# A cross-attention kernel's beginning rebuilt: weight scale from a bound, four row slots, maxima over partitions on TensorE, large loads on 128 partitions

## The chip, the cores and the metric

The kernel runs on one core of a Trainium2 chip. The metric is device time in microseconds (us) of one execution; shorter is better. The profile is one execution recorded by the hardware profiler. Its engines are TensorE (PE; its weight loads are PEld), VectorE (DVE), ScalarE (ACT), GpSimd (POOL) and SyncE (SP), whose queue issues the DMAs here.

## The reference

Cross attention without a softmax over keys, and then one dense layer picked out of eight. Inputs are x (32 batches of 100 rows, 512 wide) and ctx (32 batches of 722 rows, 512 wide).

```python
def proj(t):                       # 8 heads of 128
    return layer_norm(t, ln_g, ln_b) @ w_in.T
f_q, f_k, f_v = proj(layernorm(x)), proj(ctx), proj(ctx)
cosine = (f_q . f_k) / (|f_q| |f_k|)
# q_ratio, k_ratio: per row, from the variance of f_q, f_k
# decorr_scale: per head, from the correlations f_q^T f_q without their diagonal
# cw, vw, ww: per head, a small network on the means of f_q and f_k, softmax
mixed = cw * cosine + vw * cosine * decorr_scale + ww * q_ratio x k_ratio
x = x + concat_heads(mixed @ f_v) @ w_out.T + b_out
idx = argmax(log_softmax(logits) + gumbel(u))
x = x + layernorm(x) @ W[idx] + b[idx]
```

## The kernel before

Products of fp32 operands are made of three fp16 matmuls: each operand is split into a high and a low half, and `split_product` (lines 226 to 228) adds high by high, high by low and low by high. For that the projection weight, times the gain `ln_g`, is scaled by a power of two, taken from its largest absolute value, so that the fp16 range holds it.

**The beginning.** SP loads the gain, four blocks of `w_in` of 512 KB, the first two row tiles of x, small weights and `w_out`. POOL multiplies each head's weight by the gain (line 692). ACT takes the last column off the others and copies the folded bias (made by DVE, line 1589) into the last column. PE turns the weight, 32 transposes in fp32 (line 918), into seven banks and, for the eighth chunk, one that must be emptied first. DVE takes the largest value of each head (lines 1608 and 1613), POOL the largest over the partitions (`partition_all_reduce`, line 694), DVE makes the power of two of it (lines 171 to 174), and then ACT (line 1224) writes the high and DVE (line 1565) the low halves of the eight chunks. After the all-reduce POOL does, for the first two row tiles, the running sum of rows (`query_sum_rows`, line 582) and then the low half (`query_low`, line 587). SP meanwhile waits for the index of the picked layer and loads that layer, two of its five loads on 127 partitions (lines 492 and 496), ahead of the third row tile of x (line 510) and of the first transposes (lines 503 and 505).

**The query steps.** 25 tiles of 128 rows of x. Of tile i, normalised, split and turned by DMA, PE makes two projections, (i, 0) and (i, 1), of 12 matmuls and four heads each. In step i PE does (i, 0), the correlations of tile i-2, the four fp32 transposes of tile i-1's first half (`query_turn_hat`, line 789), (i, 1), and the transposes of the second half. The transposes wait for DVE's `query_hats` (line 1426), which needs the norms of tile i-1; DVE and ACT make these out of statistics of both projections (i-1, 0) and (i-1, 1). Within a step ACT and DVE go in a fixed, written order. The 32 transposes of `w_out` (line 927) stand between (0, 0) and (1, 0), the picked layer's work in steps 0 to 5: POOL takes its last row off (line 665), DVE its maxima (line 1571), POOL their largest over partitions (line 712), ACT its high halves (lines 1234 and 1237), POOL its low ones (line 670).

**The keys and the end.** 182 tiles of keys follow, three batches to 17 tiles of which the last has 118 rows, and two single batches whose last tiles have 82; six slots, `cin`, hold them as they land. Then come the per-head weights and 25 output steps. All orders are written by hand; semaphores alone couple the engines.

## Time and profile before

| | |
|---|---|
| time, median of 3 runs | 1713.95 us (1713.65 to 1717.39) |
| the profiled execution: its own time | 1715.39 us |
| its span | 1713.7 us, mean granted TensorE clock 0.987 |
| busy in the span | PE 1643.8 us (96%), DVE 1348.5 (79%), POOL 1240.2 (72%), ACT 1104.5 (64%) |

The span is the time from the first to the last instruction; the execution's own time has 1.7 us more around it. Matmuls are pipelined and their ends are modelled, so a busy PE is not a PE at its peak. A time such as 45.9 is counted from the span's start.

### The profile page before, as it was taken

What the parts mean: (1) busy time and instruction counts of PE and PEld (TensorE: products, weight loads), DVE (VectorE), ACT (ScalarE), POOL (GpSimd) and SP (SyncE); (2) the same over time, 40 slices, a digit from 0 to 9 for tenths busy, and PEclk for the clock granted to TensorE, in tenths of its full rate; (3) what the DMA queues carried; (4) which work ended last, traced back from release to release, by engine and by line L of the source; (5) the groups of instructions that cost most, each with busy time, mean ns of one, the idle gap of its engine ahead of it and who ended that gap; (6) DMA issues with size and microseconds to landing.
All of it is one profiled execution on the core that took longest, in us unless ns stands there. A gap on an engine that the chain in (4) does not pass through costs nothing.

```text
span 1713.7 us, 37725 instructions
## 1 busy us (share of the span) xinstructions
PE 1643.8 (96%) x10766; PEld 935.9 (55%) x10766; DVE 1348.5 (79%) x5368; ACT 1104.5 (64%) x3204; POOL 1240.2 (72%) x3145
## 2 busy tenths in 40 slices
PE   2879999999999999999999999999999999999998
PEld 1445555555555655555555555555565565544444
DVE  6557778788888888888888888888888888676665
ACT  4566665677777767767677777777767776343332
POOL 4455547888888888888888888888888888522221
PEclk7889999999999999999999999999999999999999
DMA  6223323333333434333333343333333332033333
GB/s 171 66 50 75 76 62 84 71 81 81 78 84 78 78 81 78 85 78 79 83 78 81 80 81 78 78 81 81 82 78 83 75 79 65 18 91 95 97 98 89
DMA packets 291892, 137.37 MB, mean 80 GB/s; under 512 B 255371, under 2 KB 256294, under 8 KB 291685
## 3 DMA queue, kind: packets, MB, share of 16 engines
q1 hardware_dynamic: 287936, 128.14, 33.2%
q10 hardware_dynamic: 3748, 6.82, 1.1%
q8 instruction: 87, 1.43, 0.3%
q14 instruction: 121, 0.98, 0.2%
HBM read 67.12 MB, written 6.55 MB: 43 GB/s over the span
## 4 chain that ended last, share of the span: by engine, by line
PE 85%; DVE 4%; POOL 4%; issue 4%; ACT 1%; DMA 1%; SPq 1%; POOLq 0%; DVEq 0%; ACTq 0%
PE bank L226 21%; PE bank L227 21%; PE bank L228 21%; PE bank L849 5%; PE bank L851 5%; PE bank L876 3%; PE bank L865 1%; PE bank L789 1%; PE bank L892 1%; PE bank L899 1%; PE bank L893 1%; DVE scratch L1484 1%; DMA scratch<-scratch 1%; POOL scratch L635 1%; PE bank L802 0%
## 5 line engine op out<-in xcount | busy, mean ns | idle before, releaser
L226 PE MATMUL bank<-wh,scratch 128*128 128x512 f16 (+2 forms) x1856 | 705.9, 380 | 15.5 <-DMA scratch<-scratch 12.6
L227 PE MATMUL bank<-wl,scratch 128*128 128x512 f16 (+2 forms) x1856 | 705.7, 380 | 0.0
L228 PE MATMUL bank<-wh,scratch 128*128 128x512 f16 (+2 forms) x1856 | 705.6, 380 | 0.0
L1162 ACT ACTIVATE scratch<-bank,rc 128x128 f16<-128x128 f32 (+2 forms) x1456 | 396.2, 383 | 63.4 <-DVE rc L1476 44.7
L1484 DVE SCALAR_TENSOR_TENSOR scratch<-bank,rc,scratch 128x128 f16<-128x128 f32 (+2 forms) x1456 | 390.9, 342 | 55.2 <-ACT scratch L1162 55.2
L635 POOL TENSOR_TENSOR scratch<-scratch,cf 128x512 f16<-128x512 f16 (+1 forms) x364 | 374.5, 1048 | 11.9 <-ACT scratch L1162 9.0
L240 DVE BATCH_NORM_STATS2 hb<-bank 128x6 f32<-128x128 f32 (+1 forms) x1656 | 347.4, 278 | 34.4 <-PE bank L228 33.6
L228 PEld LDWEIGHTS bank<-wh,scratch 128*128 128x128 f16 (+2 forms) x1856 | 185.2, 100 | 217.3 <-issue 2.7
L226 PEld LDWEIGHTS bank<-wh,scratch 128*128 128x128 f16 (+2 forms) x1856 | 186.6, 101 | 193.9 <-DMA scratch<-scratch 17.1
L227 PEld LDWEIGHTS bank<-wl,scratch 128*128 128x128 f16 (+2 forms) x1856 | 185.2, 100 | 174.0 <-issue 3.2
L605 POOL TENSOR_TENSOR scratch<-xh,scratch 128x512 f16<-128x512 f32 (+1 forms) x182 | 210.5, 1156 | 12.7 <-ACT scratch L1136 12.7
L849 PE MATMUL bank<-scratch 128*128 128x132 f16 (+3 forms) x1616 | 205.2, 220 | 4.2 <-POOL scratch L627 3.7
L851 PE MATMUL bank<-scratch 128*128 128x130 f16 (+3 forms) x1616 | 204.9, 220 | 0.0
L849 PEld LDWEIGHTS bank<-scratch 128*128 128x128 f16 (+3 forms) x1616 | 157.1, 97 | 29.9 <-issue 10.6
L851 PEld LDWEIGHTS bank<-scratch 128*128 128x128 f16 (+3 forms) x1616 | 156.7, 97 | 19.9 <-issue 0.3
L1127 ACT ACTIVATE xh<-scratch,aff 128x511 f32<-128x511 f32 (+1 forms) x182 | 156.9, 862 | 0.5 <-DVE aff L1455 0.5
L1141 ACT ACTIVATE hb<-hb 128x16 f32<-128x16 f32 (+1 forms) x182 | 40.6, 223 | 164.7 <-DVE hb L240 164.5
L1442 DVE BATCH_NORM_STATS2 bst<-scratch 128x6 f32<-128x512 f32 (+1 forms) x182 | 120.9, 664 | 16.2 <-DMA scratch<-in_ctx_dram 16.2
L650 POOL TENSOR_TENSOR scratch<-scratch 128x512 f32<-128x512 f32 x25 | 31.7, 1267 | 125.3 <-DMA scratch<-in_x_dram 125.3
L1136 ACT ACTIVATE scratch<-xh 128x512 f16<-128x512 f32 (+1 forms) x182 | 114.8, 631 | 5.8
L1183 ACT ACTIVATE qu<-bank 128x400 f32<-128x400 f32 x64 | 32.3, 504 | 102.0 <-PE bank L876 102.0
L1471 DVE TENSOR_REDUCE ss<-hb 128x8 f32<-128x32 f32 (+1 forms) x182 | 33.8, 186 | 68.8 <-ACT hb L1141 68.8
(261 smaller groups left out, 2257.6 us busy)
## 6 DMA issues: line engine op xcount, KB each, us to landing
scratch<-in_ctx_dram SPq DMA_DIRECT2D x170, 256.0 KB
scratch<-in_x_dram SPq DMA_DIRECT2D x50, 256.0 KB, 2.9
scratch<-scratch SPq DMA_TRANSPOSE x462, 2.4
out_dram<-scratch ACTq DMA_DIRECT2D x25, 256.0 KB, 2.6
scratch<-in_ctx_dram SPq DMA_DIRECT2D x10, 236.0 KB
qu<-in_L_xattn_w_in_dram SPq DMA_DIRECT2D x4, 512.0 KB, 7.7
qu<-in_L_xattn_w_out_dram SPq DMA_DIRECT2D x1, 2048.0 KB, 11.1
qu<-in_L_ffn_W_dram SPq DMA_DIRECT2D x1, 768.0 KB
```

Of the source, the lines that this page charges most:

```text
L226: nc.tensor.matmul(bank[0:n, :], hi, w_hi, start=start, stop=False, skip_group_check=True)
L227: nc.tensor.matmul(bank[0:n, :], hi, w_lo, start=False, stop=False, skip_group_check=True)
L228: return nc.tensor.matmul(bank[0:n, :], lo, w_hi, start=False, stop=stop, skip_group_check=True)
L240: last = nc.vector.bn_stats(hb[0:n, par, half * HH + k, :], bank[0:n, k * D:k * D + D])
L605: nc.gpsimd.tensor_tensor(xhl[0:n, k, :], xh[0:n, k, :], xhh[0:n, k, :], ALU.subtract).then_inc(k_lo, 1)
L635: nc.gpsimd.tensor_tensor(kq[0:n, k, hs, :], kh[0:n, k, hs, 2:RC], col(HALF, n).unsqueeze(2).to_broadcast([n, HH, D]), ALU.mult).then_inc( ...
L849: nc.tensor.matmul(bank[:, at + 2:at + MC], kq[0:hi, k, h, :], moving[:, 2:MC], start=(first and h % MB == 0), stop=False, skip_group_chec ...
L851: last = nc.tensor.matmul(bank[:, at:at + RC], kl[0:hi, k, h, :], moving[:, 0:RC], start=False, stop=end, skip_group_check=True)
L1127: nc.scalar.activation(xh[0:n, k, 0:DIM - 1], cin[0:n, T % CB, 0:DIM - 1], ACT.Identity, bias=aff[0:n, k, 1:2], scale=aff[0:n, k, 0:1]).th ...
L1162: last = nc.scalar.activation(kh[0:n, k, h, 2:RC], bank[0:n, n_h * D:n_h * D + D], ACT.Copy, scale=rc[0:n, k, h:h + 1])
L1442: nc.vector.bn_stats(bst[0:n, k, :], cin[0:n, T % CB, :]).then_inc(x_bn, 1)
L1484: last = nc.vector.scalar_tensor_tensor(out=kl[0:n, k, h, :], in0=bank[0:n, n_h * D:n_h * D + D], scalar=rc[0:n, k, h:h + 1], in1=kh[0:n, ...
```

## The change

- **Weight scale.** The power of two no longer comes from the largest product of weight and gain, but from a bound: the largest raw weight, times the larger of the largest gain and a multiple of the largest bias. DVE reduces each raw block as it lands (`w_top`). The largest over partitions is made by a transpose on PE (`turn_tops`), a reduction of one row by DVE, and a product with a column of ones on PE (`spread_top`). Both all-reduces of the beginning go; two others, after the keys, stay. The bias enters scaled by 1/64, and the constant column of the normalised rows is 64 times larger until the keys are done (a wait is added to `out_normalise`).
- **Order.** POOL's low half comes ahead of the row sum. `fold_bias` writes straight into the last column; the weight chunks that don't hold that column are turned without waiting for it. The eighth chunk has bank 0. The choice of the layer is moved behind the last `weights_low`.
- **Rows of x.** Four slots in place of two, the last two lying over two slots of `cin`; tiles 1 to 3 are loaded up front, behind the weight.
- **The picked layer.** Loaded in query step 2 by one load of 128 partitions, one broadcast of its last row and, once these rows have landed, the bias row. Its work is spread out: one chunk a step on POOL (steps 3 to 6), DVE (4 to 7), ACT (12 to 15) and POOL (13 to 16); its maxima go over the partitions on PE in steps 10 and 11.
- **`w_out`.** Four transposes at the end of each of the steps 2 to 9, and ACT's copy of them (`out_weights`) in the steps 3 to 10.
- **Keys.** Every tile but the last is loaded as 128 rows.

```diff
-                    if n in (1, 2):
-                        sp.dma_start(xin[:, n - 1, :], xf[rows(n - 1), :]).then_inc(q_ld[n - 1], 16)
+                    for i in ((0,), (), (), (1, 2, 3))[n]:
+                        sp.dma_start(xin[:, i, :], xf[rows(i), :]).then_inc(q_ld[i], 16)
...
-                sp.dma_start(f_raw[0:P - 1, CH - 1, :], f_rows[0:P - 1, CH - 1, :]).then_inc(ld_f, 16)
...
-                sp.dma_start(f_last3[0:P - 1, :], f_last_row.partition_broadcast(P - 1)).then_inc(ld_f, 16)
...
+                def load_routed():
+                    sp.wait_ge(route_idx, 1)
...
+                    sp.dma_start(f_raw[:, :, :], f_rows).then_inc(ld_f, 16)
+                    sp.dma_start(f_last, f_last_row.partition_broadcast(P)).then_inc(ld_last, 16)
...
                 def query_step(i, k):
-                    if i >= 2:
-                        sp.wait_ge(q_xhat, i - 1)
-                        sp.dma_start(xin[:, k, :], xf[rows(i), :]).then_inc(q_ld[k], 16)
-                        query_turn(i - 2, k)
+                    if has(i + 2):
+                        query_turn(i, k)
+                    if has(i + XR):
+                        sp.wait_ge(q_xhat, i + 1)
+                        sp.dma_start(xin[:, i % XR, :], xf[rows(i + XR), :]).then_inc(q_ld[i % XR], 16)
+                    if i == 2:
+                        routed.append(load_routed())
+                    if i == 3:
+                        load_routed_bias(routed[0])
...
+                    if T < XR - 2:
+                        sp.wait_ge(q_xhat, QT - 2 + T)
                     wait(sp, k_xhat, T - CB + 1)
+                    n = min(P, NB * NK - row)
...
POOL
                     pool.tensor_tensor(w_g[:, h, :], w_raw[:, h, :], g_bc, ALU.mult).then_inc(w_gain, 1)
-                pool.wait_ge(w_max, 1)
-                pool.partition_all_reduce(col(WMAX), col(WMAXP), P, RMAX).then_inc(w_all, 1)
-                for i in range(2):
-                    query_sum_rows(i, i)
-                    query_low(i, i)
+                    if h == H - 3:
+                        query_low(0, 0)
+                        query_sum_rows(0, 0)
+                query_low(1, 1)
+                pool.wait_ge(w_bias, H)
+                query_sum_rows(1, 1)
...
PE
+                turn_tops(w_max, col(WMAXP), w_tops)
+                turn_weights(0, range(CH - 1))
+                spread_top(w_bound, cf[0:1, WTOP:WTOP + 1], w_all)
+                turn_weights(0, (CH - 1,))
+                turn_weights(1, range(CH - 1))
+                pe.wait_ge(w_power, 1)
+                turn_weights(1, (CH - 1,))
                 query_proj(0, 0, 0)
...
                 query_proj(0, 0, 1)
...
+                    if i == 1:
+                        turn_small_weights()
+                    if 2 <= i < 2 + H:
+                        turn_out_weights(i - 2)
+                    if i == 10:
+                        pe.wait_ge(ot_act, H)
+                        turn_tops(f_max, col(FMAXP), f_tops)
+                    if i == 11:
+                        spread_top(f_bound, cf[0:1, FTOP:FTOP + 1], f_all)
...
ACT
+                less_last(0)
+                less_last(1)
+                query_deviation(0, 0)
+                less_last(2)
+                query_normalise(0, 0)
+                query_high(0, 0)
+                less_last(3)
+                less_last(4)
+                act.wait_ge(w_power, 4)
+                for n in range(CH - 1):
+                    weights_high(n)
+                less_last(5)
...
+                    if 3 <= i < 3 + H:
+                        out_weights(i - 3)
...
-                    if i == 4:
-                        routed_high(range(CH // 2))
-                    if i == 5:
-                        routed_high(range(CH // 2, CH))
+                    if 12 <= i < 12 + CH:
+                        routed_high((i - 12,))
...
DVE
+                for n in range(WP2):
+                    dve.wait_ge(ld_w[n], 16)
+                    last = v.tensor_reduce(w_top[:, n:n + 1], w_raw[:, 2 * n:2 * n + 2, :], AX.XY, ALU.max, apply_absolute_value=True)
+                    if n == 1:
+                        query_moments(0, 0)
+                link(last)
+                v.tensor_reduce(col(WMAXP), w_top, AX.X, ALU.max).then_inc(w_max, 1)
+                query_affine(0, 0)
...
+                link(v.tensor_reduce(cf[0:1, GMAX:GMAX + 1], g_bc[0:1, :], AX.X, ALU.max, apply_absolute_value=True))
+                link(v.tensor_reduce(cf[0:1, BMAX:BMAX + 1], b_bc[0:1, :], AX.X, ALU.max, apply_absolute_value=True))
+                link(v.tensor_scalar(cf[0:1, BMAX:BMAX + 1], cf[0:1, BMAX:BMAX + 1], DIM / XB / 2.0, None, ALU.mult))
+                link(v.tensor_tensor(cf[0:1, GMAX:GMAX + 1], cf[0:1, GMAX:GMAX + 1], cf[0:1, BMAX:BMAX + 1], ALU.max))
+                dve.wait_ge(w_tops, 1)
+                link(v.tensor_reduce(cf[0:1, TMP:TMP + 1], TOPS, AX.X, ALU.max))
+                v.tensor_tensor(cf[0:1, WTOP:WTOP + 1], cf[0:1, GMAX:GMAX + 1], cf[0:1, TMP:TMP + 1], ALU.mult).then_inc(w_bound, 1)
+                fold_bias(0)
+                dve.wait_ge(w_all, 1)
+                power_of_two(v, chain(dve, w_power), col(WMAX), col(WP), col(WS), 1.0, TOP)
+                for h in range(1, HH):
                     fold_bias(h)
+                query_moments(1, 1)
+                for n in range(CH):
+                    weights_low(n)
+                    if n == 1:
+                        query_affine(1, 1)
+                query_moments(2, 0)
                 for h in range(HH, H):
                     fold_bias(h)
...
+                query_affine(2, 0)
+                for n in range(CH, 2 * CH):
+                    weights_low(n)
```

## Rows read from the trace of the kernel before

**Rows 1.** Windows by stage: stretch, length, each engine's busy, PEclk, DMA share, GB/s.

```profile
core 0 of [0], span 1713.7 us
...
0.00:45.90 45.90, 8.95 (x33) 6.19 (x33) 28.32 (x66) 21.09 (x47) 19.56 (x29) 0.73 0.66 169
45.90:51.00 5.10, 5.10 (x13) 1.87 (x14) 0.00 (x0) 0.00 (x0) 0.00 (x0) 0.50 0.23 50
51.00:62.30 11.30, 10.25 (x65) 6.73 (x64) 5.48 (x23) 8.90 (x20) 6.71 (x6) 0.96 0.30 54
62.30:122.00 59.70, 47.33 (x292) 26.86 (x290) 36.74 (x131) 34.66 (x75) 31.75 (x73) 0.91 0.22 54
242.70:360.00 117.30, 109.53 (x734) 60.66 (x733) 94.11 (x397) 76.53 (x234) 92.31 (x238) 1.00 0.32 71
360.00:1470.00 1110.00, 1109.50 (x7650) 651.68 (x7647) 934.73 (x4075) 790.35 (x2485) 962.13 (x2552) 1.00 0.35 79
```

**Rows 2.** What PE waited for, 45.9 to 122 us: total, times, longest.

```profile
PE bank L789 <- DVE scratch L1426: 13.4, 6, 6.6
```

**Rows 3.** The chain that ended last, 28 to 46 us: start, length, what.

```profile
28.17 0.38 POOL cf L694
...
28.63 9.36 issue
...
40.32 1.25 POOL acc_q L582
```

**Rows 4.** Timeline of SP's queue: start, length of the issue, what.

```profile
4.25 0.59 SPq L476 DMA_DIRECT2D qu<-in_L_xattn_w_in_dram  x1
...
25.26 9.70 SPq L510 DMA_DIRECT2D scratch<-in_x_dram  x1
```

**Rows 5.** DMA issues of 38 to 42 us: count, us to landing.

```profile
scratch<-scratch SPq DMA_TRANSPOSE x1, 5.5
```

**Rows 6.** DMA issues of the whole span: count, KB each, median us to landing.

```profile
scratch<-scratch SPq DMA_TRANSPOSE x462, 2.4
...
qu<-in_L_xattn_w_in_dram SPq DMA_DIRECT2D x4, 512.0 KB, 7.7
```

**Rows 7.** DVE by line, 0 to 45.9 us: count, busy us, mean ns, idle before.

```profile
L1589 DVE CUSTOM_DVE_ANT_0 qu<-qu 128x512 f32<-128x512 f32 x8 | 10.1, 1260 | 3.4 <-DMA qu<-in_L_xattn_w_in_dram 3.3
L1565 DVE SCALAR_TENSOR_TENSOR wl<-bank,cf,wh 128x512 f16<-128x512 f32 x8 | 5.5, 745 | 0.1
L1608 DVE TENSOR_REDUCE qu<-qu 128x1 f32<-128x512 f32 x4 | 2.7, 669 | 0.1
...
L1596 DVE TENSOR_SCALAR qu<-qu 1x8 f32<-1x8 f32 x1 | 1.1, 1104 | 0.0
...
L171 DVE TENSOR_SCALAR cf<-cf 128x1 f32<-128x1 f32 x1 | 0.2, 154 | 0.6 <-POOL cf L694 0.6
```

**Rows 8.** Timeline of PE: start, us, instruction (the first of its block), idle before.

```profile
45.90 0.61 PE L226 MATMUL bank<-wh,scratch 128*128 128x512 f16 x1 [11.76 <-DMA scratch<-scratch]
...
62.27 0.38 PE L226 MATMUL bank<-wh,scratch 128*128 128x512 f16 x1
...
103.04 0.48 PE L789 MATMUL bank<-ident,scratch 128*128 128x128 f32 x1 [2.21 <-DVE scratch L1426]
...
157.29 0.38 PE L226 MATMUL bank<-wh,scratch 128*128 128x512 f16 x1
...
163.92 0.66 PE L789 MATMUL bank<-ident,scratch 128*128 128x128 f32 x4
164.41 0.38 PE L226 MATMUL bank<-wh,scratch 128*128 128x512 f16 x1
...
242.75 0.38 PE L226 MATMUL bank<-wh,scratch 128*128 128x512 f16 x1
```

**Rows 9.** Timeline of DVE about 163 us, the same columns.

```profile
163.21 1.25 DVE L1426 TENSOR_TENSOR scratch<-bank,rc 128x512 f32<-128x512 f32 x2
```

**Rows 10.** Timeline of ACT about 98 us, the same columns.

```profile
97.87 1.32 ACT L1234 ACTIVATE qu<-qu,cf 128x512 f32<-128x512 f32 x2
```

More of the change, by code:

```diff
@@ L189, in build @@
         assert CH == HH and HD == 2 * DIM and NR - HD >= 3 * DIM
-        ld_route, ld_wo, ld_f, ld_g, ld_b, ld_small, ld_zero = (sem(f"ld_{n}") for n in ("route", "wo", "f", "g", "b", "small", "zero"))
-        WP2 = H // 2
+        ld_route, ld_wo, ld_f, ld_g, ld_b, ld_small, ld_last = (sem(f"ld_{n}") for n in ("route", "wo", "f", "g", "b", "small", "last"))
         ld_w = [sem(f"ld_w{n}") for n in range(WP2)]
@@ L310, in build @@
         assert cv.at == at_free
-        q_ld = [sem("q_ld0"), sem("q_ld1")]
+        q_ld = [sem(f"q_ld{n}") for n in range(XR)]
         q_th = [sem("q_th0"), sem("q_th1")]
@@ L908, in out_turn_ratios, with turn_weights @@
                     last.then_inc(z_t, 1)
-                def turn_weights(n):
-                    half, c = n // CH, n % CH
-                    if n == 7:
-                        pe.wait_ge(wt_lo, 4)
+                def turn_weights(half, chunks):
                     for k in range(HH):
-                        if c == 0:
-                            pe.wait_ge(w_sub, half * HH + k + 1)
-                        last = nc.tensor.transpose(W_BANKS[n][:, k * P:k * P + P], w_g[:, half * HH + k, c * P:c * P + P], ident[:, :])
-                    last.then_inc(wt_pe, 1)
+                        if CH - 1 in chunks:
+                            pe.wait_ge(w_bias, half * HH + k + 1)
+                        pe.wait_ge(w_sub, half * HH + k + 1)
+                        for c in chunks:
+                            last = nc.tensor.transpose(W_BANKS[half * CH + c][:, k * P:k * P + P], w_g[:, half * HH + k, c * P:c * P + P],
+                                                       ident[:, :])
+                            if k == HH - 1:
+                                last.then_inc(wt_pe, 1)
@@ new lines, in turn_tops, with spread_top, turn_small_weights @@
+                def turn_tops(ready, tops, done):
+                    pe.wait_ge(ready, 1)
+                    nc.tensor.transpose(TOPS, tops, ident[:, :]).then_inc(done, 1)
+                def spread_top(ready, top, done):
+                    pe.wait_ge(ready, 1)
+                    nc.tensor.matmul(TOP, ones[0:1, :], top, start=True, stop=True, skip_group_check=True).then_inc(done, 1)
+                def turn_small_weights():
+                    pe.wait_ge(wt_lo, 2 * CH)
+                    pe.wait_ge(ld_small, 96)
+                    for c in range(2):
+                        nc.tensor.transpose(banks[0][:, c * P:c * P + P], w1_raw[:, c * P:c * P + P], ident[:, :])
+                    nc.tensor.transpose(banks[0][:, 2 * P:2 * P + 3], w2_raw[0:3, :], ident[0:3, 0:3]).then_inc(small_pe, 1)
@@ L1251, in _, with less_last @@
                 link(nc.scalar.activation(r_g, r_g, ACT.Ln, scale=-1.0))
-                for h in range(H):
+                def less_last(h):
                     act.wait_ge(w_gain, h + 1)
@@ L1267, in _ @@
+                for n in range(CH - 1):
+                    weights_high(n)
+                less_last(5)
+                query_deviation(1, 1)
+                weights_high(CH - 1)
+                less_last(6)
                 query_normalise(1, 1)
                 query_high(1, 1)
[L1269 to L1270 removed]
+                less_last(7)
+                query_deviation(2, 0)
+                for n in range(CH, 2 * CH - 1):
                     weights_high(n)
+                query_normalise(2, 0)
@@ L1583, in _ @@
                 link(v.tensor_scalar(r_sc, logits_t, r_m, None, ALU.subtract))
-                dve.wait_ge(ld_b, 16)
-                def fold_bias(h):
-                    dve.wait_ge(ld_w[h // 2], 16)
-                    v.tensor_tensor_reduce(out=junk, in0=w_raw[:, h, :], in1=b_bc, scale=1.0, scalar=0.0,
-                                           op0=ALU.mult, op1=ALU.add, accum_out=bias_col[:, h:h + 1]).then_inc(w_bias, 1)
-                    dve.wait_ge(w_bias, h + 1)
-                for h in range(HH):
-                    fold_bias(h)
@@ L1624, in _ @@
                 alpha(v.tensor_scalar(col(C_DENQ), col(C_NUM), 0.5 / QR_SCALE, None, ALU.mult))
-                for n in range(8):
-                    weights_low(n)
-                query_moments(2, 0)
+                dve.wait_ge(route_act, 4)
+                link(v.tensor_scalar(r_sc, r_sc, r_ls, None, ALU.subtract))
+                link(v.tensor_tensor(r_sc, r_sc, r_g, ALU.subtract))
+                link(v.max(r_top, r_sc))
+                v.max_index(r_idx, r_top, r_sc).then_inc(route_idx, 1)
                 def query_step(i, k):
```

195 lines of the change are left out of this document (80 added, 115 removed).

## The prediction

> **What bounds the kernel now.** I read the windows by stage first. PE is packed from 62.3 us on except in three places; over the keys it is busy 1109.5 of 1110 us [rows 1]. So the end comes when PE's work ends, and only PE's idle time or slow clock can be won. The change touches the stretch to 122 us: PE is busy 8.95 us of the first 45.9, and 47.3 of the 59.7 from 62.3 on. The five microseconds at 45.9 ran at a granted clock of 0.50, the lower of PE's two levels (1.2 GHz against 2.4) [rows 1].
>
> The timeline of PE gives three marks: the first projection (0, 0) starts at 45.90, the projection (1, 1) at 62.27, the last, (24, 1), at 242.75 [rows 8]. What holds each back:
>
> - *To 45.90.* PE waited 11.76 us for a turned tile [rows 8]. The chain tells why [rows 3]: the all-reduce takes 0.38 us and then POOL starts nothing for 9.36; its two first steps (row sum 1.25, low half) follow, and only then does SP turn the low half. That transpose took 5.5 us to land, where the median is 2.4 [rows 5, 6]. SP itself had been held for 9.70 us in issuing a load of x behind the loads on 127 partitions [rows 4].
> - *62.27 to 242.75.* 180.5 us for 23 steps. A steady step takes 7.12 (157.29 to 164.41) [rows 8], so 23 take 163.8 and 16.7 are lost. PE's waits for DVE's `query_hats` are 13.4 in six times [rows 2]; one of these, about 1.0, lies before 62.27, so 12.4 are gaps and 4.3 are left, which I put down to the lower clock, whose mean was 0.91 in that stretch [rows 1]. The longest gap, 6.6, is step 4's all-reduce of the picked layer. Two of 2.2 are the steps in which ACT writes that layer's high halves [rows 8, 10].
> - *A steady step has no slack.* DVE's pair of `query_hats` starts at 163.21, so its first half ends near 163.84, and PE takes it at 163.92 [rows 8, 9]. Whatever lengthens the chain of statistics, norm and hats costs its whole length, unless PE has more to do meanwhile.
>
> **The change, part by part.**
>
> *Start of (0, 0).* The new beginning is a chain on DVE. The last weight block was issued at 4.25 us, and such a block lands in 7.7 (median) [rows 4, 6]: 11.95. The median block had less ahead of it than the last one, but one tile of x now comes behind the weight; I take 12.3. DVE reduces it: twice a 512-wide reduction of 0.67 [rows 7], 1.3, and 0.2 for the four tops: 13.9. Then x's scale (two small ops, 0.4), two one-row maxima (1.3), and five small ops at 0.15 [rows 7], 0.8, with the transpose and the product on PE (0.6 in all, as four such transposes take 0.49 [rows 8]): 17.0. A fold, 0.7 like any pass over 512 columns, and the power of two (four small ops with a wait each, 0.8): 18.5. Then three folds, two x moments (0.67 and two small ops, 1.0 each), four `weights_low` at 0.75, an affine and four folds, before the last chunk can be turned: 2.1 + 2.0 + 3.0 + 0.4 + 2.8 = 10.3, and 0.3 for the turn: 29.1.
>
> That has no collisions. A fold took 1.26 on the average, and an op on 1x8 1.10 [rows 7], while POOL multiplied the weight; alone such a small op takes 0.15. Here POOL's last two products, low halves and sums run beside the bound and the first fold. I count four collisions at 0.9, and half a microsecond for waits of ACT on the chain (x's scale must go DVE, ACT, DVE): 33.2. With none it is 29.1; with all eight folds and two small ops held for most of a POOL pass of 1.25 [rows 3], ten times 1.1, 40. I take 33.2, as the only rows with POOL beside DVE show collisions. The other 24 transposes of the weight (8.95 us of PE in all [rows 1]), ACT's high halves and POOL's products run under this chain; if they are late they push it. The four halves of x turned by DMA (2.4 us [rows 6]) are done by 22, as the low half no longer follows the row sum and an all-reduce. So (0, 0) starts 12.7 earlier (5.9 to 16.8).
>
> Here a rule speaks against the change. The rows say that the all-reduce is 0.38 us of work and 9.36 of nothing behind it [rows 3]. The Trainium skill, GPSIMD Engine Reference, section "4.1 Engine selection", sends a reduction along partitions to GpSimd. By it, the move would save 0.38 and cost 0.6 on PE; by the rows, it saves 9.7 for the same 0.6, and I go by the rows. The collisions are in it too: SBUF — State Buffer, section "SBUF: two separate sides", has DVE and GpSimd shut each other out of a shared pair of ports for a whole instruction, for DVE ops with two SBUF inputs or in a two-port mode. The fold's 1.26 agrees.
>
> *(0, 0) to (1, 1).* Before 16.4 us, with `w_out`'s 32 transposes in between. Now (0, 0) takes 5.1 at the lower clock [rows 1]; PE did little before it, as it did before 45.9. The clock rose about 6 us after the first projection's start (0.50 to 51.0, then 0.96 [rows 1]), so (0, 1) takes 2.6 to 5.1, I take 2.9. From its end to (1, 1) goes the chain of statistics and hats: a steady loop of 7.12 less a projection of 2.59 (157.29 to 159.88 at 12 matmuls), 4.5. Together 12.5: 3.9 gained (1.6 to 4.2).
>
> *(1, 1) to (24, 1).* 163.8, plus the moved work. `w_out`: four transposes at 0.49 [rows 8] at the end of eight steps, 3.9; they give the chain 0.5 more, which covers DVE's maxima (0.67, of which some 0.4 falls into a wait for ACT anyway); without that cover 2.7 more. POOL's row subtraction (1.25 a step) hides in POOL's idle time. Small weights and the two PE pieces of the maximum: 0.8. ACT's high halves: two chunks (1.32 and as much again) cost 2.21 before [rows 8, 10]; one chunk a step stands at the same place, so four times 1.1, 4.4: nothing won there. In all 172.9 against 180.5: 7.6 gained. Bounds: 11 if one chunk's delay finds slack; a loss of 1 if maxima and sums are uncovered and the clock falls twice.
>
> The new waits: SP waits for the layer's index only in step 2, with the transposes of step 3 queued behind; the index is made by 35 us, before step 2, so nothing waits. POOL's `query_sum_rows(1)` waits for all folds, and `query_low(2)` behind it; the turned tile 2 is needed only two steps later. Loading the picked layer (1.3 MB) holds step 3's transposes for some 4 us against a step of 7. ACT's `out_normalise` waits for a memset after the last key, long done.
>
> *Keys and end.* Loads of 118 rows as 128: PE was idle 0.5 of 1110 us, so 0 to 0.5. The stretch 242.7 to 360, idle 7.8, keeps its order: 0, bounds 2 either way.
>
> Sum: 12.7 + 3.9 + 7.6 = 24.2 off the execution profiled, 1715.4: 1691.2. That one lies 1.4 above the median of the three runs shown, which leaves 1689.8 against it; I say 1690.
>
> **The rivals.**
>
> *Collisions everywhere.* (0, 0) starts at 40, and 7 of the 24 are gone: 1697; with a clock that rises late, 1700. For: L1589 at 1.26 and the four 1x1 ops on the bound's way. Against: POOL has only eleven passes in that time, five of them before the bound.
>
> *More than reckoned.* Few collisions and slack for ACT's chunks: 4 and 3 more, 1683. For: the small ops that do collide can be those that wait anyway. Against: no slack at 163.9 [rows 8, 9].
>
> *Slower.* Place: the loop of a query step. Price: whatever the new order in SP, POOL and ACT adds to the chain, 23 times. It decides from 24.2 / 23 = 1.05 us a step; at 1.3 the time is 1720. For: no slack. Against: only 16 of the 23 steps get anything, and 0.5 of it is PE's.
>
> *The gap is not the all-reduce's.* POOL's 9.36 us of nothing belong to whatever comes first after a long wait, and a like gap stays in step 4. The low half of tile 0 then comes at some 27 instead of 18, its turn lands at 30, still ahead of 33; only step 4's gap of 6.6 stays: 1697. This is what GPSIMD Engine Reference of the Trainium skill, section "4.1 Engine selection", would lead one to expect, as it sends this reduction to GpSimd. For: the chain names nothing in those 9.36 us [rows 3]. Against: they stand right behind the all-reduce, and the longest of PE's six waits [rows 2] is the step with the other one.
>
> *The loads do nothing.* The transposes were late from the picked layer's loads as such, not from their 127 partitions; then step 3's wait 5 to 10 us once: 1697. For: 5.5 and 9.70 beside them. Against: 9.70 us in one issue [rows 4], behind some 0.5 MB on 127 partitions, while the 2 MB of the whole `w_in`, four such blocks, landed in 7.7 each [rows 6].
>
> **How the numbers follow.** Chances: forecast 0.66 (1685 to 1696), collisions 0.13, more 0.10, all-reduce 0.03, loads 0.04, slower or no gain 0.04. The range 1682 to 1701 takes in all but the slower one and the tails of the others. Within 0.2% (3.4 us), which is about what a measurement of this kernel can tell from no change: faster 0.95, same 0.02, slower 0.03.
>
> **What would show it.** Right: no all-reduce and no POOL gap before the keys; (0, 0) near 33, (1, 1) near 46, (24, 1) near 219; gaps of 1.1 before the hats in steps 13 to 16 and none of 6.6; the keys' 1110 us unchanged. Wrong: (0, 0) at 40 with DVE's folds at 1.3 or more; gaps in each of the steps 2 to 11; a stretch behind 242.7 that grows as the earlier one shrinks.

## The result, and the profile after

The changed kernel takes 1688.47 us (median of 4 runs, 1687.83 to 1689.73) against 1713.8 for the kernel before beside it: ratio 0.9848, 95% interval 0.9831 to 0.9866. The profiled execution took 1688.47 us, its span is 1686.7, 27.0 shorter. All lines are now those of the changed kernel: `split_product` is 228 to 230, the hats' transposes 813, `query_hats` 1469, `fold_bias` 1631, the power of two 172 to 175, POOL's weight products 717, its row sum 603, its low half 608.

Windows by stage of the changed kernel (columns as in [rows 1]):

```profile
0.00:31.74 31.74, 9.74 (x36) 6.30 (x37) 22.68 (x56) 19.52 (x39) 16.54 (x27) 0.83 0.69 215
31.74:43.04 11.30, 9.93 (x41) 4.29 (x40) 10.04 (x36) 4.83 (x10) 5.02 (x10) 0.87 0.19 49
43.04:100.00 56.96, 56.96 (x393) 34.82 (x391) 44.87 (x162) 41.30 (x95) 37.77 (x84) 1.00 0.42 94
100.00:214.56 114.56, 109.68 (x752) 65.13 (x751) 86.60 (x312) 81.38 (x178) 65.17 (x155) 1.00 0.30 71
360.00:1444.00 1084.00, 1082.54 (x7483) 636.36 (x7482) 912.57 (x3981) 768.89 (x2424) 935.66 (x2492) 1.00 0.35 79
```

From 43.04 to 100 PE is busy all the time, and 4.88 us are missing between 100 and 214.56; before, 12.4 of 59.7 us were missing in one stretch [rows 1]. PE's timeline has the three marks that [rows 8] has for before, and the waits that are left:

```profile
31.74 0.63 PE L228 MATMUL bank<-wh,scratch 128*128 128x512 f16 x1
42.55 0.66 PE L813 MATMUL bank<-ident,scratch 128*128 128x128 f32 x4 [1.37 <-DVE scratch L1469]
43.04 0.38 PE L228 MATMUL bank<-wh,scratch 128*128 128x512 f16 x1
131.98 0.66 PE L813 MATMUL bank<-ident,scratch 128*128 128x128 f32 x4 [1.22 <-DVE scratch L1469]
214.56 0.38 PE L228 MATMUL bank<-wh,scratch 128*128 128x512 f16 x1
```

(0, 0) starts at 31.74, (1, 1) at 43.04, (24, 1) at 214.56. Of the waits for the hats, [rows 2], one of 1.37 is left in step 1, one of 1.22 in each of the steps 13 to 16 (the row at 131.98 and three like it), and one of 0.61 at the keys. The view of PE's waits sums them (total, times, longest), 6.9 where the long one alone was 6.6:

```profile
PE bank L813 <- DVE scratch L1469: 6.9, 6, 1.4
```

The start itself, DVE and POOL, timeline:

```profile
16.62 0.76 DVE L1651 TENSOR_TENSOR cf<-cf 1x1 f32<-1x1 f32 x1
17.30 0.67 DVE L1631 CUSTOM_DVE_ANT_0 qu<-qu 128x512 f32<-128x512 f32 x1
17.32 1.78 POOL L603 TENSOR_TENSOR acc_q<-acc_q,xh 128x512 f32<-128x512 f32 x1
18.89 0.15 DVE L175 TENSOR_SCALAR cf<-cf 128x1 f32<-128x1 f32 x1
19.07 2.93 POOL L717 TENSOR_TENSOR qu<-qu 128x512 f32<-128x512 f32 x2
19.08 1.79 DVE L1631 CUSTOM_DVE_ANT_0 qu<-qu 128x512 f32<-128x512 f32 x1
20.91 1.63 DVE L1631 CUSTOM_DVE_ANT_0 qu<-qu 128x512 f32<-128x512 f32 x1
22.59 0.69 DVE L1631 CUSTOM_DVE_ANT_0 qu<-qu 128x512 f32<-128x512 f32 x1
30.71 0.69 DVE L1631 CUSTOM_DVE_ANT_0 qu<-qu 128x512 f32<-128x512 f32 x1
```

The bound is ready at 17.4, the power of two at 19.0, the last fold at 31.4. Two folds run beside POOL's last two products and take 1.79 and 1.63 us, the next 0.69. I took these for collisions, and two orders of POOL below put that to the test.

Not all of the gain reaches the end. The first key projection starts 28.2 us earlier (245.77 to 217.58), the span ends 27.0 earlier. The keys gain 1.5 more: one matmul of theirs stands at 1090.03 before and at 1060.35 after, 29.7 earlier, and from there to 1464.04 and 1434.36 both kernels take the same 374.01. Then 2.75 are lost in one stretch, which holds the per-head network, with the same 442 matmuls (window of before, then of after):

```profile
1464.04:1543.53 79.49, 73.06 (x442) 38.69 (x441) 51.40 (x157) 34.14 (x73) 26.05 (x50) 0.98 0.19 50
```

```profile
1434.36:1516.60 82.24, 75.29 (x442) 38.86 (x441) 51.58 (x158) 34.26 (x73) 26.43 (x51) 0.96 0.19 50
```

PE is busy 2.2 us longer at a mean granted clock of 0.96 instead of 0.98; other work is the same. In the fourteen traces of this study the stretch took 79.5 to 83.8 us, at a mean clock of 0.98 to 0.94; the kernel before has the shortest, and the rest show no order that an edit explains. So totals are uncertain by a few microseconds, and the marks tell the edits apart better.

### The profile page after: what moved, and what is told of

Its sections match the earlier page's. It is cut to its first block, busy times and chain, and to the rows that moved or that the text cites. A ratio compares the mean times of both kernels' runs of the same rounds, so it can differ in the third digit from the quotient of the medians.

```text
span 1686.7 us, 37741 instructions
## 1 busy us (share of the span) xinstructions
PE 1639.7 (97%) x10772; PEld 934.1 (55%) x10772; DVE 1346.7 (80%) x5371; ACT 1100.5 (65%) x3196; POOL 1234.6 (73%) x3144
## 4 chain that ended last, share of the span: by engine, by line
PE 88%; DVE 4%; POOL 3%; ACT 2%; issue 1%; DMA 1%; SPq 1%; POOLq 0%; ACTq 0%; DVEq 0%
PE bank L228 22%; PE bank L229 22%; PE bank L230 22%; PE bank L873 5%; PE bank L875 5%; PE bank L900 3%; PE bank L889 2%; PE bank L813 1%; PE bank L923 1%; PE bank L916 1%; PE bank L917 1%; DVE scratch L1527 1%; POOL scratch L656 1%; PE bank L826 1%; PE bank L825 1%
## 5 line engine op out<-in xcount | busy, mean ns | idle before, releaser
L873 PEld LDWEIGHTS bank<-scratch 128*128 128x128 f16 (+3 forms) x1616 | 156.8, 97 | 29.7 <-issue 10.5
```

The source lines that it names most:

```text
L873: nc.tensor.matmul(bank[:, at + 2:at + MC], kq[0:hi, k, h, :], moving[:, 2:MC], start=(first and h % MB == 0), stop=False, skip_group_chec ...
```

## The experiments

Marks in us: start of (0, 0), of (1, 1), of the first key projection. Ratios are to the kernel before on the same chip.

| kernel | (0, 0) | (1, 1) | key | span | median | ratio, 95% interval |
|---|---|---|---|---|---|---|
| before | 45.90 | 62.27 | 245.77 | 1713.7 | 1713.8 | 1 |
| changed | 31.74 | 43.04 | 217.58 | 1686.7 | 1688.47 | 0.9848, 0.9831 to 0.9866 |
| before, maxima on PE | 45.69 | 61.62 | 237.93 | 1705.9 | 1708.65 | 0.9957, 0.9941 to 0.9972 |
| before, layer on 128 | 39.63 | 54.72 | 237.61 | 1707.6 | 1709.98 | 0.9967, 0.9954 to 0.9980 |
| before, both | 35.09 | 50.39 | 225.72 | 1696.8 | 1698.37 | 0.9904, 0.9889 to 0.9919 |
| changed, layer's all-reduce back | 31.41 | 42.73 | 229.13 | 1699.9 | 1701.58 | 0.9915, 0.9900 to 0.9931 |
| changed, layer on 127 | 31.56 | 43.61 | 235.72 | 1705.0 | 1705.69 | 0.9945, 0.9929 to 0.9960 |
| changed, keys in 118 rows | 31.33 | 42.99 | 217.58 | 1688.3 | 1691.54 | 0.9874, 0.9858 to 0.9889 |
| changed, chunk in ACT's wait | 31.52 | 43.16 | 212.64 | 1683.7 | 1684.65 | 0.9813, 0.9800 to 0.9827 |
| changed, row sum later | 31.50 | 42.88 | 217.47 | 1687.0 | 1688.71 | 0.9847, 0.9834 to 0.9861 |
| changed, products first | 30.10 | 42.35 | 216.95 | 1684.7 | 1687.18 | 0.9847, 0.9834 to 0.9861 |
| changed, bound early | 30.98 | 42.90 | 217.50 | 1687.1 | 1688.04 | 0.9844, 0.9831 to 0.9858 |
| changed, bound and spread early | 29.71 | 41.03 | 215.63 | 1685.7 | 1687.68 | 0.9847, 0.9832 to 0.9862 |
| put together | 28.58 | 39.50 | 206.47 | 1677.2 | 1679.14 | 0.9791, 0.9777 to 0.9804 |

**The maxima alone, in the kernel before.**

```diff
-                pool.partition_all_reduce(col(WMAX), col(WMAXP), P, RMAX).then_inc(w_all, 1)
...
+                turn_tops(w_max, col(WMAXP), w_tops)
+                spread_top(w_bound, cf[0:1, WTOP:WTOP + 1], w_all)
...
-                        pool.partition_all_reduce(col(FMAX), col(FMAXP), P, RMAX).then_inc(f_all, 1)
...
+                    if i == 3:
+                        turn_tops(f_max, col(FMAXP), f_tops)
+                    if i == 4:
+                        spread_top(f_bound, cf[0:1, FTOP:FTOP + 1], f_all)
```

> The kernel before with nothing changed but the two maxima over partitions, which go to TensorE (weight and picked layer); loads, order and weight scale stay. Theory (the gap of POOL belongs to the all-reduce): POOL goes on at 28 with its sums and low halves, so the low half of tile 0 is ready near 33 instead of 42; SP is still held to 35 by the loads, and the turned tile needs 5.5 us; the first projection starts at 37 to 40 instead of 45.9 (6 to 9 us gained), and the 6.6 us gap in step 4 goes (5 to 6 gained): 1699 to 1703 against 1713.9. Rival (the gap belongs to whatever POOL starts after a long wait): the first projection stays at 45 to 46, at most the step-4 gap goes: 1707 to 1714.

The layer's high halves also come one step later in this kernel, in the steps 5 and 6, and its low halves in step 6.

Timeline of POOL, SP's queue and PE in this kernel (its own line numbers):

```profile
24.48 1.60 POOL L589 TENSOR_TENSOR scratch<-xh,scratch 128x512 f16<-128x512 f32 x1
...
25.27 9.69 SPq L512 DMA_DIRECT2D scratch<-in_x_dram  x1
35.01 1.64 SPq L505 DMA_TRANSPOSE scratch<-scratch  x1
36.70 4.65 SPq L507 DMA_TRANSPOSE scratch<-scratch  x1
...
45.69 0.61 PE L228 MATMUL bank<-wh,scratch 128*128 128x512 f16 x1 [10.01 <-DMA scratch<-scratch]
```

POOL has the low half of tile 0 ready at 26.1, 14 us earlier than before, and it is worth nothing: SP is still in the load of x to 35, and PE waits 10.0 us for the turned tile. At the start the theory missed (0.2 us, not 6 to 9). The rival's numbers came, but not for its reason, as POOL was free. The other all-reduce did give 7.6 in the query loop ((0, 0) to the first key 192.2 against 199.9 us).

**The load alone, in the kernel before.**

```diff
-                sp.dma_start(f_raw[:, 0:CH - 1, :], f_rows[:, 0:CH - 1, :]).then_inc(ld_f, 16)
-                sp.dma_start(f_raw[0:P - 1, CH - 1, :], f_rows[0:P - 1, CH - 1, :]).then_inc(ld_f, 16)
...
-                sp.dma_start(f_last3[0:P - 1, :], f_last_row.partition_broadcast(P - 1)).then_inc(ld_f, 16)
+                sp.dma_start(f_raw[:, :, :], f_rows).then_inc(ld_f, 16)
```

> The kernel before with nothing changed but the load of the picked layer: one transfer on 128 partitions, its last row put in when that has landed, and the masked copy of the last row made by POOL; both all-reduces stay. Theory (127 partitions make the load slow): SP is no longer held 9.7 us, and the turned low half lands in 2.4 instead of 5.5 us, but it still follows the all-reduce: the first projection starts near 43 instead of 45.9, and the time is 1710 to 1712. Rival (the loads do nothing here, or the layer's bytes as such slow the tile): unchanged, 1713 to 1715.

```profile
22.38 0.35 SPq L506 DMA_DIRECT2D scratch<-in_x_dram  x1
23.04 1.31 SPq L499 DMA_TRANSPOSE scratch<-scratch  x1
37.15 1.19 SPq L501 DMA_TRANSPOSE scratch<-scratch  x1
...
27.30 0.38 POOL L696 PARTITION_ALL_REDUCE cf<-cf  x1 [8.64 <-DVE cf L1617]
34.75 1.25 POOL L581 TENSOR_TENSOR acc_q<-acc_q,xh 128x512 f32<-128x512 f32 x1 [7.07 <-issue]
...
39.63 0.61 PE L226 MATMUL bank<-wh,scratch 128*128 128x512 f16 x1 [6.38 <-DMA scratch<-scratch]
```

SP's 9.70 us are 0.35 now, and (0, 0) starts 6.3 earlier, twice the forecast; POOL's 7.07 us behind the all-reduce hold the low half to 37. The rival falls: the layer itself is still loaded at the same place, and on 128 partitions it holds nobody. (The edit also does without the second copy of the last row, 254 KB on 127 partitions.)

**Both.**

> The kernel before with both of the earlier single edits, and nothing else of the change: the two maxima over partitions on TensorE and the picked layer loaded on 128 partitions. Alone the maxima moved the first projection by 0.2 us (45.90 to 45.69) and the load by 6.3 (to 39.63). Theory (two holds side by side, SP's behind the load and POOL's behind the all-reduce, each covering the other): together the first projection waits only for the weights and starts near 36, 10 us earlier; with the 7.2 us that the query loop won without its all-reduce the time is 16 to 18 us below the kernel before, about 1697. Rival (the two add up): 6.5 us at the start, 13 to 14 in all, about 1700 to 1701.

PE now waits for DVE's low halves of the weight, and for no tile:

```profile
34.18 1.12 PE L917 MATMUL bank<-ident,qu 128*128 128x128 f32 x4 [4.40 <-DVE wl L1580]
35.09 0.63 PE L228 MATMUL bank<-wh,scratch 128*128 128x512 f16 x1
```

0.2 and 6.3 apart, 10.8 together: two holds stood side by side, and each hid the other. The theory held. What is left to the changed kernel, 3.4 us at the start and 8.1 of the 28.2 at the keys all told, comes from the rest of the change (the bound, the order, the slots of x, the spread-out work); no run takes these apart.

**One all-reduce put back** into the changed kernel, for the layer's maximum, in POOL's step 10.

```diff
+                        pool.partition_all_reduce(col(FMAX), col(FMAXP), P, RMAX).then_inc(f_all, 1)
...
-                        turn_tops(f_max, col(FMAXP), f_tops)
...
-                        spread_top(f_bound, cf[0:1, FTOP:FTOP + 1], f_all)
```

> The changed kernel with one part undone: the picked layer's maximum over partitions is again POOL's all-reduce, in step 10; the weight's stays on TensorE. Theory: POOL starts nothing for some 7 to 9 us around it, PE gets a gap of 5 to 7 us before the hats or a turned tile in steps 10 to 12, and the time is 1693.5 to 1695.5 against 1688.5. Rival (the gap in step 4 of the kernel before came from the loads or from a wait in general): no gap over 1.5 us, 1688 to 1689.

```profile
118.74 0.38 POOL L737 PARTITION_ALL_REDUCE cf<-cf  x1 [5.72 <-issue]
126.82 0.20 POOL L252 TENSOR_TENSOR rsm<-hb 128x8 f32<-128x8 f32 x1 [7.70 <-issue]
...
133.56 1.12 PE L816 MATMUL bank<-ident,scratch 128*128 128x128 f32 x4 [10.47 <-DVE scratch L1469]
```

The gap is the all-reduce's, and dearer than forecast: POOL starts nothing for 5.72 us ahead of it as well as for 7.70 behind, 13.8 in all. Its idle time of a step, 2.85, covers some of it; PE loses 10.47, the first key comes 11.6 later. DVE had the column that it reduces ready at 98.3, in step 8, so no wait for data is in this. The Trainium skill, GPSIMD Engine Reference, section "4.1 Engine selection", sends a reduction along partitions to GpSimd; here that choice made the first key 11.6 us later than the transpose and the product on PE.

**The layer on 127 partitions put back**, in its new place (step 2).

```diff
-                    sp.dma_start(f_raw[:, :, :], f_rows).then_inc(ld_f, 16)
+                    sp.dma_start(f_raw[:, 0:CH - 1, :], f_rows[:, 0:CH - 1, :]).then_inc(ld_f, 16)
+                    sp.dma_start(f_raw[0:P - 1, CH - 1, :], f_rows[0:P - 1, CH - 1, :]).then_inc(ld_f, 16)
...
+                    sp.dma_start(f_last3[0:P - 1, :], f_last_row.partition_broadcast(P - 1)).then_inc(ld_last, 16)
```

> The changed kernel with one part undone: the picked layer comes again in 127 rows plus one, with the last row spread over 127 partitions, but in its new place, step 2. Theory (127 partitions hold SP's queue wherever the load stands): SP is held for some 10 us in steps 2 to 4, a turned tile comes late, PE gets one or two gaps of 4 to 8 us in all; 1693 to 1698 against 1688.5. Rival (the new place, two tiles ahead of PE, hides the slow load): no gap over 1.5 us, 1688 to 1690.

The DMA view of 40 to 80 us gives GB/s in slices of one microsecond; then SP's queue and PE:

```profile
GB/s 110 64 97 193 70 152 408 252 25 27 35 166 121 35 25 27 25 27 25 131 42 25 27 25 31 25 27 25 24 294 276 349 0 0 0 0 0 0 0 18
```

```profile
50.65 10.71 SPq L501 DMA_TRANSPOSE scratch<-scratch  x1
61.40 4.66 SPq L503 DMA_TRANSPOSE scratch<-scratch  x1
...
70.41 0.61 PE L228 MATMUL bank<-wh,scratch 128*128 128x512 f16 x1 [15.72 <-DMA scratch<-scratch]
```

From 48 us on the core moves 24 to 42 GB/s in 18 of 21 slices where it had moved 408; the two loads on 127 partitions, 254 KB each, fill some 20 us at 25 GB/s. SP needs 15.4 us to issue one tile's two transposes, and PE stands for 15.72: this single undo costs 18.1 us at the first key, two thirds of the whole gain. PE's gap is twice the 4 to 8 us that were forecast. The rival (the new place hides it) is wrong. The Trainium skill, DMA: Bandwidth & Descriptors, section "Why a DMA increments its semaphore by 16 and not by 1", says that a transfer's count of DMA engines is the largest number up to 16 that divides the slowest dimension of both its sides, and that 127 partitions leave one; the 25 GB/s of most of these slices, a sixteenth of 408, agree.

**The key tiles in their own rows.**

```diff
-                    n = min(P, NB * NK - row)
```

> The changed kernel with one part undone: the key tiles are loaded with the rows of their batch alone (118 or 82 rows), not with 128. Theory (as forecast, 0 to 0.5 us: PE is idle 0.5 of 1110 us over the keys, the tiles are loaded ahead): 1688 to 1689.5, DVE's waits for loads of key tiles back from 4.8 to some 16 us in all. Rival (SP held by rows that are not 128, as with the layer's 127): the seam or the first keys get gaps of 1 us and more each, 1690 to 1695.

```profile
319.37 0.38 PE L228 MATMUL bank<-wh,scratch 128*128 128x512 f16 x1 [0.89 <-DVE scratch L1526]
```

The first key is at the same 217.58, and 1.3 us are lost by the middle of the keys, 0.89 of it in this one gap, which the changed kernel does not have. DVE waits 18.3 us for loads of key tiles instead of 4.8. The loss is over the 0.5 forecast, and the median lies in the rival's range, but the gaps of 1 us and more that the rival wanted at the seam and the first keys did not come. The medians are 3.1 apart, with intervals that overlap; the trace shows 1.6 of it.

**ACT's chunk inside its wait.**

```diff
                     query_half_high(i - 1, 1 - k)
+                    if 12 <= i < 12 + CH:
+                        routed_high((i - 12,))
                     query_hat_out(i - 1, 1 - k, 1)
...
-                    if 12 <= i < 12 + CH:
-                        routed_high((i - 12,))
```

> The changed kernel with ACT's chunk of the picked layer's high halves (0.71 + 0.63 us in each of steps 12 to 15) moved within the step, from its end to the place between the half-scaled high halves and the second copy of the turned hats, where ACT waits 1.39 us for PE. Theory (the four gaps of 1.22 us are the chunk's delay of the next step's squares, and nothing else): the four steps take 7.12 instead of 8.38 us, 4.9 us are gained, 1683.6 against 1688.5. Rival 1 (ACT has no room at all in these steps, or the copy frees the bank too late): the gaps move, at most 1 us gained, 1687.5 to 1688.5. Rival 2 (what the steps gain is given back at the seam to the keys): the last projection of the query tiles 5 us earlier, but 1686 to 1688.5.

```profile
132.02 1.14 ACT L1148 ACTIVATE scratch<-scratch 128x512 f16<-128x512 f16 x2
133.06 0.71 ACT L1272 ACTIVATE qu<-qu,cf 128x512 f32<-128x512 f32 x1
133.80 0.63 ACT L1275 ACTIVATE fh<-qu 128x512 f16<-128x512 f32 x1
134.56 0.60 ACT L1136 ACTIVATE qu<-bank 128x512 f32<-128x512 f32 x1
```

The two operations fill the wait to the last tenth, and the copy at 134.56 no longer waits. All four gaps are gone, the first key comes 4.94 earlier. The span keeps 3.0 of it; most of the rest went in the stretch of the per-head network, 83.8 us here against 82.2.

**Row sum later, then products first** (two orders of POOL).

```diff
-                    if h == H - 3:
-                        query_low(0, 0)
-                        query_sum_rows(0, 0)
-                query_low(1, 1)
+                query_low(0, 0)
+                pool.wait_ge(w_bias, HH)
+                query_sum_rows(0, 0)
+                query_low(1, 1)
```

That is products first. In the other kernel the row sum alone goes behind the loop:

```diff
-                        query_sum_rows(0, 0)
+                query_sum_rows(0, 0)
                 query_low(1, 1)
```

> The changed kernel with one operation of POOL moved: the row sum of tile 0 (1.78 us at 17.32) goes behind POOL's last two weight products. Theory (DVE's second and third fold of the bias take 1.79 and 1.63 us instead of 0.68 since POOL multiplies beside them, and this delays all that follows): the products end near 20.3 instead of 22.0, the folds lose 1 to 1.5 us less, the first projection starts near 30.6 instead of 31.74; 1687.3 against 1688.5. Rival 1 (the row sum collides with the folds as a product does): same start within 0.3 us. Rival 2 (the start hangs on ACT's row subtractions, not on the folds): same start.

> The changed kernel with POOL's order at the start changed: all eight weight products first, then the low half of tile 0, and its row sum only behind DVE's fourth fold, where DVE works on one input from SBUF. Theory (the second and third fold take 1.79 and 1.63 us instead of 0.68 because POOL works on two inputs beside them): with POOL waiting there, both take 0.7; what follows is 1.8 to 2.1 us earlier, the first projection starts at 29.6 to 30.0 instead of 31.74. Rival (the folds are slow for another reason, the copies of ACT or the transposes of PE beside them): they stay at 1.6 to 1.8, same start. Of the earlier start the total keeps all (1686.4) if PE's clock rises by as much earlier, and next to nothing (1688) if the first projection only runs longer at the low clock, as when the start was 0.75 us earlier and the projection (1, 1) 0.14.

Folds of the one and of the other:

```profile
18.96 1.68 DVE L1631 CUSTOM_DVE_ANT_0 qu<-qu 128x512 f32<-128x512 f32 x1
20.68 1.63 DVE L1631 CUSTOM_DVE_ANT_0 qu<-qu 128x512 f32<-128x512 f32 x1
```

```profile
19.49 0.69 DVE L1631 CUSTOM_DVE_ANT_0 qu<-qu 128x512 f32<-128x512 f32 x1
20.23 0.69 DVE L1631 CUSTOM_DVE_ANT_0 qu<-qu 128x512 f32<-128x512 f32 x1
...
21.74 1.27 POOL L603 TENSOR_TENSOR acc_q<-acc_q,xh 128x512 f32<-128x512 f32 x1 [3.76 <-DVE qu L1631]
```

A fold that starts while POOL is in a pass over two inputs is lengthened, by the row sum as by a product (rival 1 of the first); with POOL waiting the same folds take 0.69. So the 2.04 us that the two folds lost are collisions. The one that starts later waits: in the changed kernel the first fold, at 17.30, keeps its 0.67, and the row sum that starts at 17.32 takes 1.78 instead of 1.26. The start comes only 1.64 earlier, as with the products first two operations on single numbers fall beside POOL (1.11 and 0.77 us, where the changed kernel has 0.15 and 0.76) and the power of two is 0.41 later. The Trainium skill, SBUF — State Buffer, section "SBUF: two separate sides", says that a VectorE operation with two SBUF inputs and a GpSimd operation that reads SBUF lock each other out for a whole instruction; 1.63 against 0.69 agrees. But (1, 1) gained only 0.7. Of the first projection's 12 matmuls the first 7 came 0.43 apart in the changed kernel, and all 12 here, before the spacing fell to 0.22: PE's clock rose 3.0 us after the start there and 5.1 here.

**The bound early, then its product early on PE.**

```diff
+                    if n == 0:
...
+                        link(v.tensor_reduce(cf[0:1, GMAX:GMAX + 1], g_bc[0:1, :], AX.X, ALU.max, apply_absolute_value=True))
+                        link(v.tensor_reduce(cf[0:1, BMAX:BMAX + 1], b_bc[0:1, :], AX.X, ALU.max, apply_absolute_value=True))
...
-                turn_weights(0, range(CH - 1))
                 spread_top(w_bound, cf[0:1, WTOP:WTOP + 1], w_all)
+                turn_weights(0, range(CH - 1))
```

The last three lines are in the second kernel alone.

> The changed kernel with four of DVE's operations moved: the one-row maxima of gain and bias (0.66 and 0.67 us) and the two small ones behind them stand after the first weight block, where DVE waits 1.93 us for a load, instead of on the way to the bound. Theory (the chain of DVE from the last weight block over the bound to the folds sets the first projection): the power of two is ready 1.3 to 1.7 us earlier than 19.05, the first projection starts at 30.0 to 30.5 instead of 31.74, and the time is 1687.0 against 1688.5. Rival (POOL's last products, which end at 22.0, and ACT's row subtractions behind them set it): the power of two comes earlier, the first projection by 0.4 us at most.

> The changed kernel with the maxima of gain and bias early, as before, and besides the product that spreads the bound over the partitions set ahead of the first twelve weight transposes in PE's order. Theory (the bound was ready at 15.1 in the earlier run, but its product stood in PE's queue behind transposes that wait for ACT's row subtractions, so the power of two still came at 19.05): now the power of two is ready near 16.6, ACT's copies and DVE's folds follow 1.4 to 2.4 us earlier, the first projection starts at 29.3 to 30.0. Rival (POOL's last products and ACT's row subtractions set all that follows): the power of two early, the first projection at 30.6 to 31.0 as in that run.

The bound and its product in the one, the power of two and a fold in the other:

```profile
14.93 0.15 DVE L1652 TENSOR_TENSOR cf<-cf 1x1 f32<-1x1 f32 x1
...
17.63 0.58 PE L954 MATMUL bank<-cf,ones 1*128 1x1 f32 x2
```

```profile
16.65 0.15 DVE L175 TENSOR_SCALAR cf<-cf 128x1 f32<-128x1 f32 x1
17.96 1.63 DVE L1631 CUSTOM_DVE_ANT_0 qu<-qu 128x512 f32<-128x512 f32 x1
```

In the first the bound is there at 15.1 and lies 2.5 us, since PE, which works in order, does twelve transposes of the weight first. Neither theory nor rival saw that. The power of two is no earlier; the start is, by 0.75, since the first fold is out of the way of POOL's row sum and the second takes 1.04 instead of 1.79. With the product ahead of them the start comes 2.0 earlier, and (1, 1) and the first key keep all of it. The medians of these four kernels (1687.2 to 1688.7) don't tell them from the changed one; the marks do.

**Put together**, with two more edits: DVE makes the hats ahead of the moments of the tile after next, and PE turns the small weights ahead of the hats of step 1.

```diff
-                    either(query_moments, key_moments, i + 3, 1 - k)
                     if has(i - 1):
                         query_hats(i - 1, 1 - k)
+                    either(query_moments, key_moments, i + 3, 1 - k)
+                    if has(i - 1):
                         query_q_low(i - 1, 1 - k)
```

> The changed kernel with what the runs so far point to, put together: ACT's chunk of the picked layer inside its wait (4.9 us measured at the start of the keys), the maxima of gain and bias early and the bound's product ahead of the transposes (start 2.0 us earlier measured, 29.71), POOL's weight products first (1.6 measured, 30.10), and two new ones for the only gap left in the query loop, 1.3 us in step 1: DVE makes the hats before the moments of the tile after next (0.95 us of work off the way), and PE turns the small weights (0.46 us) in that gap instead of behind it. Theory (the parts stand on one chain, DVE's and then PE's, and add up): first projection at 27.6 to 28.6, projection (1, 1) at 38.0 to 39.5, first key projection 8 to 9.5 us earlier than 217.58; 1679 to 1680.5 against 1688.5. Rival 1 (the two start edits save the same waits): first projection at 29.5, 1681 to 1682. Rival 2 (the start runs on at the low clock, and the hats' new place takes from the copies of later steps what it gives to step 1): only the chunk's 4.9 stay, 1683 to 1684.

```profile
39.01 0.65 PE L813 MATMUL bank<-ident,scratch 128*128 128x128 f32 x4 [0.23 <-DVE scratch L1469]
```

1679.14 us, faster than both kernels. The parts add up, and 1.6 to 3.1 us more than forecast came at the first key (11.1 earlier): a steady step takes 6.95 us (140.86 to 147.81) instead of 7.12, which I put down to the hats, made earlier now, no longer keeping PE waiting. From (1, 1) to the first key it is 167.0 us, 2.5 less than with the chunk's move alone. That the total fell into its range all the same is partly chance: the span keeps 9.5 of the 11.1, as the stretch of the per-head network took 83.6 us.

## Why the prediction was right, and where it was not

The forecast, 1690, was 1.5 us too slow. By the marks it missed by more: 28.2 were won at the first key where 24.2 was said, every stretch up to there a little better than forecast, and the keys added 1.5. That the total came so close is partly luck, as 2.75 were lost in a stretch of which the prediction said nothing, and as the profiled execution of before, on which the marks stand, was 1.6 slower than its kernel's median.

- *(0, 0) at 33.2.* It came at 31.74: 14.2 saved, 12.7 said. The chain is the one that was reckoned (bound 17.0 said, 17.4 measured; power of two 18.5 and 19.0). The collisions cost 3.2 (folds of 1.79, 1.63 and 1.19 for 0.69, an addend of 0.76 for 0.15) where four times 0.9 stood; the half microsecond for ACT's waits was not needed, and the rest of the chain took 0.5 less. The halves of x were not all "done by 22": POOL has tile 1's low half at 28.7, but nothing needs it before (1, 0) at 38.4.
- *The price of the all-reduce at the start.* "By the rows, it saves 9.7" failed as the price of one edit: by itself it saved 0.2. The chain of waits shows one of two late parts; SP's 9.70 us stood in [rows 4] beside it. The price was also reckoned from behind alone: in the query loop POOL stands 5.7 us ahead of the all-reduce too; at the start it waits 8.64 us for DVE there, which can hide such a stand. The sum did not suffer, because the start was reckoned as the new chain and not as old time less savings.
- *(0, 0) to (1, 1), 12.5.* 11.30. The clock rose 3.0 us after the start, not six, so (0, 0) took 4.1 instead of 5.1 and (0, 1) 2.6 instead of 2.9; the chain behind came as said (4.6 for 4.5). The clock is the uncertain part: it rose after 3.0 to 5.1 us in the traces of the changed kernel and of those made from it.
- *(1, 1) to (24, 1), 172.9.* 171.5. The four gaps of 1.1 came as 1.22 each. A step with `w_out` took 7.39, not 7.61: of the 0.44 that a chunk's transposes add, 0.27 lengthened the step; a steady step of 7.12 held 0.17 that PE could do without, as the 6.95 of the last run show. "No slack" was right for the chain of the hats; PE had that little.
- *Keys 0 to 0.5.* 1.5 from the first key to their end; the run with their own rows shows 1.3 of it.
- *After the keys, nothing said.* 2.75 lost at a lower clock of PE in one stretch. Whether chance or phase of the work decides it stays open.

Of the rivals, "the gap is not the all-reduce's" and "the loads do nothing" fell by the two undos, each over 10 us. "Collisions everywhere" was half right on the mechanism: folds that start beside a pass of POOL took 1.79, 1.63 and 1.19 for 0.69, but only three of eight did. "More than reckoned" had few collisions at the start and slack for ACT's chunks: the start did come 1.5 earlier than said, the chunks found no slack where they stood. "Slower" didn't come: counted from (i, 1) to (i+1, 1) against the steady 7.12, step 1 is 0.34 longer, steps 2 to 9 are 0.27 longer by `w_out`, step 11 is 0.25 longer, and steps 12 to 15, with ACT's chunk, 1.26. These make the 7.7 us above 23 steady steps, where the kernel before lost 16.7 in its steps 1 to 5.

## What to carry to other kernels

When a wait ends late, look for what else was late at that moment before pricing its cure: here two holds covered each other, and the same edit, the maxima on PE, was worth 0.2 us at the start alone and 4.5 beside the other. Load on all 128 partitions, even if a row is then loaded twice: two loads on 127 cost 18.1 us here, the key tiles on 118 some 1.3. A small piece of work belongs inside the wait of its engine and not at the end of its step: the same 1.34 us cost 1.22 or nothing.

## What the runs showed of the hardware

- An all-reduce over partitions on POOL, 0.38 us, cost 13.8 us of POOL in the middle of the kernel, 5.72 of them ahead of it (5.93 ahead of the one in step 4 of the kernel before). The Trainium skill, GPSIMD Engine Reference, section "2.1 Instruction dispatch", tells of some 6 us without a visible instruction at the first call of a freshly loaded kernel of that engine; 5.72 agrees in size, though no run here shows the loading itself, and the 7.07 to 9.36 behind [rows 3] come on top.
- A load on 127 partitions holds not itself alone: behind it in the same queue a load of x was held 9.70 us in its issue in the kernel before, and two transposes 10.71 and 4.66 with the layer in step 2.
- The column of the granted clock seems to miss a stretch at times. In the run with the products first it shows 1.00 where matmuls still come 0.43 us apart, 8 in 2.98 us, as at 0.50 in the changed kernel. So it is at the start in nine of the fourteen traces, and the spacing of matmuls is the safer reading there (windows of both):

```profile
31.74:34.72 2.98, 2.98 (x8) 1.06 (x7) 2.69 (x8) 0.57 (x1) 2.37 (x2) 1.00 0.00 0
```

```profile
31.74:34.72 2.98, 2.98 (x8) 1.03 (x7) 2.83 (x6) 2.02 (x3) 2.29 (x3) 0.50 0.15 54
```
